# Experts' up product of a graph and mixture-of-experts kernel: three of four feature blocks as rounded high and low parts

### What does this kernel compute?

```python
h = xf @ shared_w1 + shared_b1
t = swiglu5(h, *shared_act)
z = t @ shared_w2 + shared_b2
...
w, idx = jax.lax.top_k(gate_probs, K)
...
he = jnp.einsum('nd,edh->enh', xf, expert_w1) + expert_b1[:, None, :]
te = swiglu5(he, ...)                                                   # 768 -> 384
oe = jnp.einsum('enh,ehd->end', te, expert_w2) + expert_b2[:, None, :]  # 384 -> 512
y = jnp.einsum('ne,end->nd', cw, oe)
return y + z
```

### What was edited?

Of the four feature blocks of the up product, three are now computed from rounded (fp32r) high parts and the rest that the rounding left, as high x high + low x high + high x low; the fourth stays one product in fp32. ScalarE makes the high parts of rows and weights (`rows_hi`, `split_hi`), VectorE the low ones (`rows_lo`, `split_lo`), for every block anew. The parts of the weights of even blocks stand in memory that was free, those of odd blocks where X was, so ScalarE and VectorE wait for the stores of X before block 1. X is stored by two transfers from ScalarE's queue (five tiles each) in place of ten from SyncE's. The loops of all engines are turned so that a pair's pass ends with the up product of block 2i, and the first two passes stand outside the loop.

```diff
-AHEAD = 3
+AHEAD = 5
+HEAD = 5
+FR = 3
...
+        W1H = [at("W1H0", R_XN + 8192, [128, FR, H2], F32R), at("W1H1", R_X, [128, FR, H2], F32R)]
+        W1L = [at("W1L0", R_YL + ROWB - W1B, [128, FR, H2], F32R), at("W1L1", R_X + W1B, [128, FR, H2], F32R)]
+        XGH = at("XGH", R_YH + 4096, [128, 2, FR, 128], F32R)
+        XGL = at("XGL", R_YL + 4096, [128, 2, FR, 128], F32R)
+        xgf = YF[:, 1792:2048].rearrange("p (b n) -> p b n", b=2)
...
-            for t in range(NT):
-                sp.wait_ge(z_added, t + 1)
-                sp.dma_start(out[t * NP:(t + 1) * NP, :], X[0:NP, t, :]).then_inc(out_stored, 16)
             for b in range(FREE, 4):
                 load_weights(b // 2, b % 2, b)
             with sp.Fori(2, NB // 2) as i:
@@ -512,7 +523,8 @@
                     for k in range(2):
                         load_weights(i, k, i * 2 + k)
             sp.wait_ge(zeroed, 16)
-            sp.wait_ge(out_stored, 16 * NT)
+            sp.wait_ge(out_head, 16)
+            sp.wait_ge(out_stored, 16)
...
+            def pair(i):
+                gather(i, 0, i * 2)
+                if not (isinstance(i, int) and i * 2 < AHEAD):
+                    scatter(1, i * 2 - AHEAD)
+                gather(i, 1, i * 2 + 1)
+                scatter(0, i * 2 + 1 - AHEAD)
+            pair(2)
...
+            def store(t0, t1, stored):
+                act.wait_ge(z_added, t1)
+                nc.scalar.dma_start(out[t0 * NP:t1 * NP, :].rearrange("(t p) d -> p t d", p=NP), X[0:NP, t0:t1, :]
+                                    ).then_inc(stored, 16)
+            def rows_hi(k, b):
+                act.wait_ge(xt_ps, b + 1)
+                nc.scalar.copy(xgf[:, k, :], PS[:, 4, FR * 128:D]).then_inc(xgt_f, 1)
+                nc.scalar.copy(XGH[:, k, :, :], PS[:, 4, 0:FR * 128].rearrange("p (f n) -> p f n", f=FR)
+                               ).then_inc(xgt_hi, 1)
+            def split_hi(i, k, b, h):
+                off = act.value_load(eb_i[0:1, 1, bass.ds(b, 1)], min_val=0, max_val=(NWB - 1) * WBUF)
+                cols = slice(h * INTER, (h + 1) * INTER)
+                act.wait_ge(w1_in[k], i * 32 + 32)
+                if not (isinstance(b, int) and b < 2):
+                    act.wait_ge(hb_ready, b - 1)
+                raw = WB[:, bass.ds(off, FR * H2)].rearrange("p (f n) -> p f n", f=FR)
+                nc.scalar.copy(W1H[k][:, :, cols], raw[:, :, cols]).then_inc(w1_hi, 1)
+            def pair(i):
+                rows_hi(0, i * 2)
+                sigmoid(0, i * 2 - 2)
+                split_hi(i, 0, i * 2, 0)
+                if not (isinstance(i, int) and i < 2):
+                    result(1, i * 2 - 3)
+                split_hi(i, 0, i * 2, 1)
+                turn_t(0, i * 2 - 2)
+                rows_hi(1, i * 2 + 1)
+                sigmoid(1, i * 2 - 1)
+                split_hi(i, 1, i * 2 + 1, 0)
+                result(0, i * 2 - 2)
+                split_hi(i, 1, i * 2 + 1, 1)
+                turn_t(1, i * 2 - 1)
+            split_hi(0, 0, 0, 0)
+            split_hi(0, 0, 0, 1)
+            store(0, HEAD, out_head)
+            rows_hi(0, 0)
+            rows_hi(1, 1)
+            act.wait_ge(out_head, 16)
+            split_hi(0, 1, 1, 0)
+            split_hi(0, 1, 1, 1)
+            store(HEAD, NT, out_stored)
+            pair(1)
+            pair(2)
+            with act.Fori(3, NB // 2) as i:
                 with act.If(i < last + 1):
-                    turn_t(1, i * 2 - 1)
-                    sigmoid(0, i * 2)
-                    with act.If(i < 2):
-                        result(0, 1, 1, first=True)
-                    with act.If(i > 1):
-                        result(i - 1, 1, i * 2 - 1)
-                    turn_t(0, i * 2)
-                    sigmoid(1, i * 2 + 1)
-                    result(i, 0, i * 2)
-            turn_t(1, last * 2 + 1)
-            result(last, 1, last * 2 + 1)
+                    pair(i)
+            end = ending(act)
+            sigmoid(0, end + 3)
+            result(1, end + 2)
+            turn_t(0, end + 3)
+            sigmoid(1, end + 4)
+            result(0, end + 3)
+            turn_t(1, end + 4)
+            result(1, end + 4)
...
-            def up(i, k, b, between):
+            def up(k, b, between):
                 off = pe.value_load(eb_i[0:1, 1, bass.ds(b, 1)], min_val=0, max_val=(NWB - 1) * WBUF)
-                pe.wait_ge(w1_in[k], i * 32 + 32)
-                pe.wait_ge(xgt_ready, b + 1)
+                pe.wait_ge(xgt_f, b + 1)
                 up_bank_free(b)
                 for h in range(2):
                     if h and between:
                         between()
-                    for f in range(FT):
-                        mm = nc.tensor.matmul(PS[:, 2 * k + h, 0:INTER], xgt[:, k, f, :],
-                                              WB[:, bass.ds(off + (f * H2 + h * INTER), INTER)],
-                                              start=(f == 0), stop=(f == FT - 1))
+                    cols = slice(h * INTER, (h + 1) * INTER)
+                    pe.wait_ge(w1_lo, b * 2 + (h + 1))
+                    nc.tensor.matmul(PS[:, 2 * k + h, 0:INTER], xgf[:, k, :],
+                                     WB[:, bass.ds(off + (FR * H2 + h * INTER), INTER)], start=True, stop=False)
+                    if h == 0:
+                        pe.wait_ge(xgt_ready, b + 1)
+                    for f in range(FR):
+                        for j, (x, wt) in enumerate(((XGH, W1H), (XGL, W1H), (XGH, W1L))):
+                            mm = nc.tensor.matmul(PS[:, 2 * k + h, 0:INTER], x[:, k, f, :], wt[k][:, f, cols],
+                                                  start=False, stop=(f == FR - 1 and j == 2))
                 mm.then_inc(hb_ready, 1)
...
-            for t in range(NT - 1):
-                shared_down(t)
             pe.wait_ge(tables_ready, 1)
             last = last_pair(pe)
-            turn_rows(0, 0, 0)
-            shared_down(NT - 1)
-            pe.wait_ge(xgt_ready, 1)
-            turn_rows(0, 1, 1)
-            up(0, 0, 0, None)
+            for t in range(NT):
+                if t in (6, 8):
+                    turn_rows(0, t // 8, t // 8)
+                shared_down(t)
+            up(0, 0, None)
             pe.wait_ge(z_added, EARLY)
-            up(0, 1, 1, lambda: turn_act(0, 0))
-            pe.wait_ge(xgt_ready, 2)
-            turn_rows(1, 0, 2)
-            down(0, 0, 0)
-            with pe.Fori(1, NB // 2) as i:
+            def pair(i):
+                turn_rows(i, 0, i * 2)
+                if not (isinstance(i, int) and i < 2):
+                    down(i - 2, 1, i * 2 - 3)
+                up(1, i * 2 - 1, lambda: turn_act(0, i * 2 - 2))
+                turn_rows(i, 1, i * 2 + 1)
+                down(i - 1, 0, i * 2 - 2)
+                up(0, i * 2, lambda: turn_act(1, i * 2 - 1))
+            pair(1)
+            pair(2)
+            with pe.Fori(3, NB // 2) as i:
                 with pe.If(i < last + 1):
-                    up(i, 0, i * 2, lambda: turn_act(1, i * 2 - 1))
-                    turn_rows(i, 1, i * 2 + 1)
-                    with pe.If(i < 2):
-                        down(0, 1, 1)
-                    with pe.If(i > 1):
-                        down(i - 1, 1, i * 2 - 1)
-                    up(i, 1, i * 2 + 1, lambda: turn_act(0, i * 2))
-                    with pe.If(i < last):
-                        turn_rows(i + 1, 0, i * 2 + 2)
-                    down(i, 0, i * 2)
-            turn_act(1, last * 2 + 1)
-            down(last, 1, last * 2 + 1)
+                    pair(i)
+            end = ending(pe)
+            down(last - 1, 1, end + 2)
+            up(1, end + 4, lambda: turn_act(0, end + 3))
+            down(last, 0, end + 3)
+            turn_act(1, end + 4)
+            down(last, 1, end + 4)
...
-            def rows_copy(k, b):
-                dve.wait_ge(xt_ps, b + 1)
-                v.tensor_copy(xgt[:, k, :, :], PS[:, 4, :].rearrange("p (f n) -> p f n", f=FT)).then_inc(xgt_ready, 1)
+            def rows_lo(k, b):
+                dve.wait_ge(xgt_hi, b + 1)
+                v.tensor_tensor(XGL[:, k, :, :], PS[:, 4, 0:FR * 128].rearrange("p (f n) -> p f n", f=FR), f32(XGH[:, k, :, :]),
+                                ALU.subtract).then_inc(xgt_ready, 1)
+            def split_lo(k, b, h):
+                off = dve.value_load(eb_i[0:1, 1, bass.ds(b, 1)], min_val=0, max_val=(NWB - 1) * WBUF)
+                cols = slice(h * INTER, (h + 1) * INTER)
+                dve.wait_ge(w1_hi, b * 2 + (h + 1))
+                raw = WB[:, bass.ds(off, FR * H2)].rearrange("p (f n) -> p f n", f=FR)
+                v.tensor_tensor(W1L[k][:, :, cols], raw[:, :, cols], f32(W1H[k][:, :, cols]), ALU.subtract
+                                ).then_inc(w1_lo, 1)
...
-            for t in range(1, NT - 1):
+            for t in range(1, 4):
                 z_add(t, t)
-            rows_copy(0, 0)
-            z_add(NT - 1, NT - 1)
```

(109 more changed lines are left out.)

### What does the profiler show before the change?

One profiled execution on the slowest core, in us unless ns is written; L12 is line 12 of the kernel. 1 busy time (PEld: TensorE's weight loads), 2 busy tenths in 40 slices (PEclk: granted clock), 3 DMA queues, 4 the chain that ended last, 5 costly groups with the idle time before them and its releaser, 6 DMA issues.

```text
span 908.3 us, 12470 instructions
## 1 busy us (share of the span) xinstructions
PE 811.4 (89%) x3696; PEld 583.8 (64%) x3697; DVE 485.9 (53%) x949; ACT 250.2 (28%) x502; POOL 126.6 (14%) x186
## 2 busy tenths in 40 slices
PE   4679699999999986948999958989999999999993
PEld 2555588888888863626888846887655555555551
DVE  6899481441341387899024685896343443434341
ACT  2455241331341103515221313421021222212121
POOL 2000000000000120000000500212123333333321
PEclk9985699999999995979999968979999999999997
DMA  2600000000000010000101102004698859663542
GB/s 112 205 1 2 1 1 1 0 1 1 1 1 1 29 40 9 1 1 1 47 1 53 58 1 92 22 1 176 218 355 248 297 136 367 167 180 57 135 92 32
DMA packets 32156, 71.34 MB, mean 79 GB/s; under 512 B 4254, under 2 KB 4504, under 8 KB 32110
## 3 DMA queue, kind: packets, MB, share of 16 engines
q1 hardware_dynamic: 25838, 56.04, 17.1%
q0 software_dynamic: 6272, 14.68, 8.1%
HBM read 96.53 MB, written 12.72 MB: 120 GB/s over the span
## 4 chain that ended last, share of the span: by engine, by line
PE 70%; DVE 17%; DMA 6%; issue 3%; ACT 2%; SPq 1%; ACTq 0%; DVEq 0%; POOL 0%; POOLq 0%
PE PS L994 20%; PE PS L1224 14%; PE PS L1024 9%; PE PS L1272 7%; PE PS L1117 5%; PE PS L1063 3%; DMA WB<-in_w 3%; PE PS L925 3%; DMA X<-in_x 3%; PE PS L1257 2%; DVE XN L1343 1%; PE PS L1208 1%; DVE ET L1396 1%; DVE ET L1391 1%; ACT CTR L693 1%
## 5 line engine op out<-in xcount | busy, mean ns | idle before, releaser
L994 PE MATMUL PS<-CTR,YH 125*128 125x500 f32 (+1 forms) x480 | 164.1, 357 | 2.3 <-DVE YL L1526 2.3
L994 PE MATMUL PS<-CTR,YL 125*128 125x500 f32 (+1 forms) x480 | 163.6, 356 | 0.0
L1224 PE MATMUL PS<-WB,YF 128*128 x448 | 155.9, 492 | 0.1
L1224 PEld LDWEIGHTS PS<-WB,YF 128*128 128x128 f32 x448 | 80.9, 190 | 65.7 <-issue 20.7
L994 PEld LDWEIGHTS PS<-CTR,YH 125*128 125x128 f32 x480 | 91.5, 191 | 15.5 <-DVE YL L1526 2.6
L994 PEld LDWEIGHTS PS<-CTR,YL 125*128 125x128 f32 x480 | 91.5, 191 | 13.1
L925 PE MATMUL PS<-ET 125*128 125x130 f16 x494 | 66.4, 302 | 21.1 <-DVE ET L1401 17.2
L1272 PE MATMUL PS<-WB,YF 128*128 x168 | 78.6, 605 | 1.6 <-DMA WB<-in_w 0.9
L925 PEld LDWEIGHTS PS<-ET 125*128 125x128 f16 x494 | 43.2, 128 | 45.0 <-DVE ET L1401 22.2
L1553 DVE TENSOR_TENSOR ZL<-PS,ZH 128x500 fp32r<-128x500 f32 (+1 forms) x36 | 21.1, 592 | 90.1 <-ACT ZH L745 90.1
L648 POOL DMA_INDIRECT out<-YF,dest_i x28 | 44.6, 1591 | 73.5 <-ACT YF L891 48.4
(11 more groups left out here) (363 smaller groups left out, 1369.0 us busy)
## 6 DMA issues: line engine op xcount, KB each, us to landing
WB<-in_w SPq DMA_DIRECT2D x28, 1536.0 KB
WB<-in_w SPq DMA_DIRECT2D x28, 768.0 KB
WB<-in_b SPq DMA_DIRECT2D x28, 384.0 KB
X<-in_x SPq DMA_DIRECT2D x1, 2500.0 KB
xn_dram<-XN SPq DMA_DIRECT2D x1, 2500.0 KB
out<-X SPq DMA_DIRECT2D x10, 250.0 KB
WNEXT<-in_W SPq DMA_DIRECT2D x2, 1024.0 KB, 10.1
SR<-in_sw SPq DMA_DIRECT2D x1, 1536.0 KB, 7.8
```

What stands on the lines that cost most here:

```text
L994: mm = nc.tensor.matmul(dest, lhs, rhs, start=(t == 0 and h == 0), stop=(t == NT - 1 and h == 1))
L1224: mm = nc.tensor.matmul(PS[:, 2 * k + h, 0:INTER], xgt[:, k, f, :], WB[:, bass.ds(off + (f * H2 + h * INTER), INTER)], start=(f == 0), sto ...
```

### How long did it take before?

| what | value |
|---|---|
| time, median of 3 runs | 908.5 us |
| the profiled execution's own time | 910.05 us |
| its span | 908.3 us |
| TensorE busy | 811.4 us (89%) |
| VectorE busy | 485.9 us (53%) |
| ScalarE busy | 250.2 us (28%) |
| GpSimd busy | 126.6 us (14%) |
| chain that ended last: TensorE, VectorE, DMA | 70%, 17%, 6% |
| of it the up product (L1224), the down product (L1272) | 14%, 7% |
| last addition of the shared result to X ends | 646.18 us |
| DMA, 635 to 650 us | share 0.68, 258 GB/s |
| ScalarE busy, 700 to 750 us | 10.19 us of 50 |
| granted TensorE clock, 700 to 880 us | 1.00 |

### What was predicted before the run?

The prediction took TensorE to set the expert stage's pace: 908.5 us before, less 27 us saved over 28 blocks, plus 9 us of stall at the start, gives 890.5 us; it took 890 us, range 879 to 901 us.

### What happened to the run time?

Slower: a run takes 0.92% more time than it did.

The changed kernel takes 916.0 us (median of 4 runs, 913.6 to 920.1) against 908.1 us before: a ratio of 1.0092, with a 95% interval of 1.0053 to 1.013. It is slower by 0.9%: more than the noise, since the interval lies above 1, though less than 2%. The profiled execution of the changed kernel is the slowest of its four (920.1 us), so the rows account for the 9.5 us between the two profiled executions, where the medians lie 7.9 us apart.

What follows compares the result with a forecast made beforehand.

Steps and rivals of the forecast that it cites:

- TensorE sets the pace of the expert stage: Expert stage: TensorE's chain runs without a gap, one block of 128 rows every 8.75 us before, about 7.8 us after.
- a half of the up product falls from 2.58 to about 2.1 us: Up product on TensorE: one fp32 product (0.645 us) and nine rounded ones (0.165 us each) replace four fp32 products.
- The row that it was scaled from: Profile row of rounded 500-column products, read as 20 in 4 us, used to estimate about 0.165 us for 384 columns.
- the sum's 27 us: Expert stage: 0.9 to 1.0 us saved per block, 25 to 28 us over 28 blocks, entered as 27 us.
- VectorE needs at most 7.0 us a block: Expert stage: VectorE's row copy share, two subtractions, addition and four passes stay below the new pace of about 7.8 us.
- The rival: Expert stage: splits hold up VectorE's and ScalarE's other steps, 9.2 us a block, about 930 us; chance of slower 0.07.
- The second store is issued at about 650 us: Before block 1: ScalarE rounds block 1's weights after X's first half is stored, then stores the second, 1.28 MB.
- With some 260 GB/s for the store and the weights together: Before block 1: second store lands near 658 us beside the weights; TensorE stalls 8 to 12 us, entered as 9 us.

### Why was the prediction wrong?

It forecast 890 us and a gain; the kernel took 916.0 us and lost 0.9%.

The main cause: block 1's split weights are written where X was, so ScalarE waits until the first half of X is stored and VectorE until the second is, one after the other. These two transfers took about 20 and 21.3 us, where 8 us had been assumed for the second, since they ran on about five of the 16 DMA engines beside queued weights. TensorE stood still for 28.4 us between the up products of blocks 0 and 1, with no computing engine at work from 665 to 680 us, then ran a half product at the lower clock (2 us more). With the stores spread over more DMA engines and nothing else changed, the pause fell to 11.05 us and the kernel to 899.2 us; with the experts' weights held back behind the stores as well, to 4.2 us and 893.2 us, which is 1.7% faster than before the change.

Point by point:

- *TensorE sets the pace of the expert stage, and a half of the up product falls from 2.58 to about 2.1 us.* The pace is right, the half is not quite: it took 2.22 us, since a rounded product of 384 columns took 0.174 us and not 0.165 us. (The row that it was scaled from shows 19 products of 500 columns in 4 us, not 20, which leaves the 0.165 us as it was.) Two halves at 2.58 us before would then have saved 0.72 us a block. The saving was 0.97 us all the same, a block every 7.78 us instead of 8.75 us and 27 us over 28 blocks, because one of a block's two halves had taken 2.83 us before and now takes 2.22 us like the other. Two small errors cancelled, so that the sum's 27 us came out so exactly is luck; why the one half took 0.25 us longer before was not tried.
- *VectorE needs at most 7.0 us a block and stays below the new pace.* Right: the subtractions took 1.36 us each, those of the rows 0.55 us, the addition 0.96 us, and the four other passes at most 0.62 us, 6.7 us at most. The rival, splits that slow every block to 9.2 us, did not occur: from 690 to 814 us every block took 7.8 us.
- *The second store is issued at about 650 us.* Wrong by 8 us. For that the first store had to be in by about 648 us; it held ScalarE until 657.4 us. No term of the sum stood for that wait.
- *With some 260 GB/s for the store and the weights together, it lands 8 us later, and TensorE stalls 8 to 12 us.* This is the step that failed, and the term of the sum that was mis-sized: 9 us stood for what measured 28.4 us and 2 us of slow clock. The 260 GB/s were a mean of the DMA engines over a window in the kernel before, and the step took it that a store draws on all of them. The traces show about five at work for it.

How the few engines are read from the profile: the changed kernel from 662 to 682 us, in 40 slices of half a microsecond (busy share of the 16 DMA engines in tenths, and GB/s):

```profile
DMA  9999999333333333333333333333333321000000
GB/s 406 404 420 391 422 406 379 156 135 121 135 123 133 123 135 125 123 131 135 123 123 131 131 127 123 131 127 131 123 131 127 131 102 49 0 0 0 0 0 0
```

Up to 665.5 us the weights of two blocks keep all 16 engines busy, at about 400 GB/s. Then the share falls to 0.32 and stays there: 0.32 x 16 = 5.1 engines, at 125 GB/s. For another 12 us these five carry what is left of the weights and of the store together. The DMA queues from 666 to 677 us (packets, MB, share of 16 engines), first ScalarE's with the store, then SyncE's with the weights:

```profile
q10 hardware_dynamic: 426, 0.87, 20.3%
q1 hardware_dynamic: 230, 0.54, 12.3%
```

Issued at 658.1 us, the store had moved one packet by 662 us, while the weights' queue took 88% of the engines' time. Alone, 1.28 MB at 125 GB/s would take an estimated 10.2 us; sharing the five engines with the weights, it took 21.3 us. The Trainium skill, "DMA: Bandwidth & Descriptors", section "Why a DMA increments its semaphore by 16 and not by 1", states how the number of engines is found: the largest number up to 16 that divides the slowest dimension on both sides. For 125 partitions that gives 5, and for 112 and 13 it gives 16 and 13. The trace agrees, with 5.1 engines for 125 partitions, and so does the run in which the two stores were cut into 112 and 13 partitions: they landed after 10.1 and 12.4 us. With the weights held back too, the packets of the second store alone took 72.5% of the 16 engines' time from 648.9 to 654.5 us, which is more than 11 engines.

The kernel before stored X by transfers of 125 partitions too, and was not hurt: only GpSimd's first addition to the output waited for them, 15.9 us, and TensorE never did. Its wait in the kernel before (us in total, times, longest):

```profile
POOL out L648 <- DMA out<-X: 15.9, 1, 15.9
```

With the odd blocks' split weights put elsewhere, so that no split waits for X, the second store took 25.0 us and again held GpSimd alone (that kernel, with one weights buffer fewer, took 906.2 us). The change made a slow background transfer into one that ScalarE, VectorE and, behind them, TensorE wait for. It also put the weights of two blocks ahead of it: with X stored from SyncE's queue tile by tile in front of these weights, as before, the pause was 14.0 us and the kernel took 901.1 us. The time of issue hardly mattered: with the second store issued 10 us earlier it landed 2.4 us earlier, and the kernel took 916.3 us.

What stays open is the last shared product's end, 3 us later than before in the profiled executions. About 1.1 us of it stand already in stages that the change leaves alone. The first of the shared down products, which now waits for the tables, took 3.7 us where a later one takes 2.1 us: TensorE had been idle for 3.7 us before it, and its first products came every 0.43 us instead of every 0.23 us. That the moved wait is behind this was not tried. Across the profiled executions of the changed kernel and its variants this end lies 0.9 to 3.1 us later than in the kernel before.

### What carries over to other kernels?

Before a buffer is placed where a transfer must first have left, look at how long that transfer takes, not at the mean GB/s of the stretch: a share of the DMA engines that stays flat at about 0.32 was a transfer on five of sixteen here, and queued loads on the same engines about doubled its time. Where the number of partitions has no divisor near 16, try cutting the transfer into a part of a multiple of 16 and a small rest; with 112 and 13 in place of 125 partitions that was worth 17 us here. Where a stage is moved ahead of the product that it feeds (here the splitting of weights), count the buffers again: one buffer fewer cost 12 us here.

### What did the runs show that was not expected?

- With two stores and the weights on the same five DMA engines, issuing the second store 10 us earlier brought its landing forward by 2.4 us only.
- A fifth weights buffer is worth 12 us in the kernel with splits (911.3 against 899.2 us), which fits that ScalarE's splitting wants a block's weights earlier than TensorE's product did; with four, ScalarE waited for weights eleven times between 660 and 880 us, 18.8 us in all.
- After 28 us of standing still TensorE's granted clock was at the lower level, and nine rounded products of 384 columns came every 0.32 us rather than every 0.17 us; the next half, at 687.4 us, was back at full pace.
